# Ten row buffers instead of six, later residual loads, and four smaller edits in a fused RWKV and mixture-of-experts kernel

**Profile.** One profiled execution on the slowest core, in us unless ns is written; L12 is line 12 of the kernel. 1 busy time (PEld: TensorE's weight loads), 2 busy tenths in 40 slices (PEclk: granted clock), 3 DMA queues, 4 the chain that ended last, 5 costly groups with the idle time before them and its releaser, 6 DMA issues.

```text
span 316.0 us, 5261 instructions
## 1 busy us (share of the span) xinstructions
PE 284.4 (90%) x1713; PEld 233.2 (74%) x1713; DVE 228.5 (72%) x533; ACT 143.4 (45%) x221; POOL 157.0 (50%) x168
## 2 busy tenths in 40 slices
PE   0899989999979996799999999999999999999920
PEld 0433434448979995688888999999999999999810
DVE  3877999874859994637779587599796679721495
ACT  1983769336553460283282643724623225232321
POOL 5403778878778774877425322434423324334500
PEclk9999999999999999599999999999999999999975
DMA  7999536483699644566323222795316997659662
GB/s 239 427 401 406 194 121 217 173 254 114 199 270 387 217 158 154 168 202 219 105 72 119 87 68 71 239 279 172 107 53 222 391 400 275 209 176 314 233 193 79
DMA packets 40308, 66.23 MB, mean 210 GB/s; under 512 B 5072, under 2 KB 32208, under 8 KB 40144
## 3 DMA queue, kind: packets, MB, share of 16 engines
q1 hardware_dynamic: 29632, 36.15, 34.9%
q0 software_dynamic: 6528, 18.36, 15.7%
q10 hardware_dynamic: 4112, 11.30, 10.2%
HBM read 42.55 MB, written 23.23 MB: 208 GB/s over the span
## 4 chain that ended last, share of the span: by engine, by line
PE 59%; POOL 17%; issue 9%; DMA 6%; DVE 6%; ACT 1%; POOLq 0%; DVEq 0%; ACTq 0%
PE ps L764 53%; POOL x_rows L515 17%; DMA x_rows<-wgu,place 4%; PE ps L856 4%; PE ps L774 2%; DMA wgu<-x_in 1%; DVE late L1363 1%; DMA y_tok<-arena 1%; DVE late L1302 1%; DVE late L1312 1%; DVE wgu L1000 0%; DVE arena L1047 0%; POOL wgu L504 0%; DVE late L1373 0%; DVE late L1375 0%
## 5 line engine op out<-in xcount | busy, mean ns | idle before, releaser
L764 PE MATMUL ps<-arena,wgu 128*128 128x128 f32 (+1 forms) x1024 | 133.6, 288 | 0.0
L764 PEld LDWEIGHTS ps<-arena,wgu 128*128 128x128 f32 x1024 | 126.0, 192 | 3.1
L515 POOL DMA_INDIRECT x_rows<-wgu,place x64 | 73.4, 1147 | 32.1 <-issue 16.2
L526 POOL DMA_INDIRECT y_tok<-arena x48 | 49.5, 1031 | 74.9 <-ACT arena L661 53.2
L764 PE MATMUL ps<-wdn,arena 128*128 128x256 f32 (+1 forms) x288 | 69.9, 387 | 6.5 <-ACT arena L661 4.7
L1214 DVE TENSOR_TENSOR arena<-arena,ps 128x512 f32<-128x512 f32 x36 | 24.7, 687 | 55.4 <-ACT arena L654 31.5
L764 PEld LDWEIGHTS ps<-wdn,arena 128*128 128x128 f32 x288 | 53.7, 194 | 13.4 <-issue 5.1
L764 PE MATMUL ps<-arena 128*128 128x512 f32 x96 | 43.3, 600 | 1.6 <-DVE arena L1047 1.6
L526 POOL DMA_INDIRECT y_tok<-late,arena x24 | 26.0, 1084 | 28.0 <-ACT late L661 22.8
L661 ACT COPY arena<-ps 128x512 f32<-128x512 f32 x22 | 12.9, 586 | 58.1 <-PE ps L764 43.4
L654 ACT ACTIVATE arena<-ps 128x512 f32<-128x512 f32 x36 | 21.6, 600 | 27.1 <-PE ps L764 27.0
(11 more groups left out here) (150 smaller groups left out, 291.8 us busy)
## 6 DMA issues: line engine op xcount, KB each, us to landing
wgu<-wgu_in ACTq DMA_DIRECT2D x20, 512.0 KB, 6.3
arena<-x_rows SPq DMA_DIRECT2D x72, 136.0 KB, 2.9
kv<-y_tok SPq DMA_DIRECT2D x14, 512.0 KB, 6.0
wdn<-wd_in SPq DMA_DIRECT2D x1, 4096.0 KB, 18.9
wgu<-wgu_in SPq DMA_DIRECT2D x2, 2048.0 KB, 25.8
x_rows<-zeros SPq DMA_DIRECT2D x16, 136.0 KB, 1.8
wgu<-x_in SPq DMA_DIRECT2D x4, 512.0 KB, 6.0
arena<-x_in SPq DMA_DIRECT2D x8, 256.0 KB, 7.2
```

Source lines behind the costliest of these rows:

```text
L515: pool.indirect_dma_start(out=x_rows, in_=x_row[:, t, :], in_offset=None, out_offset=bass.IndirectOffsetOnAxis(ap=place[:, t, s:s + 1], ax ...
L526: pool.indirect_dma_start(out=y_tok, in_=y_at[slot_of(i)][:, j, :], in_offset=None, out_offset=bass.IndirectOffsetOnAxis(ap=send_at[:, i, ...
L764: ins = nc.tensor.matmul(dst, lhsT(c), rhs(c), start=(c == 0), stop=(c == C - 1))
```

**Timings so far.**

| | before |
|---|---|
| median of 3 runs | 317.69 us (317.04 to 318.13) |
| profiled execution, time | 317.72 us |
| its span | 316.0 us |
| granted TensorE clock, mean | 0.97 |
| TensorE busy | 284.4 us (90%) |
| VectorE busy | 228.5 us (72%) |
| ScalarE busy | 143.4 us (45%) |
| GpSimd busy | 157.0 us (50%) |
| moved by DMA | 66.23 MB, 210 GB/s |

**Task.**

```python
xn = layernorm(x)                                  # x: 4 x 512 x 256, f32
s = rwkv(xn)   # k, v, r = three projections of shifted mixes of xn; a scan over 512 steps; times Wo
def ffn(x):
    xt = x.reshape(-1, 256)                        # 2048 tokens
    probs = softmax(xt @ w_router.T)               # 16 experts
    top_w, top_e = top_k(probs, 4)
    top_w = top_w / sum(abs(top_w))
    for e in range(16):
        coeff = sum(where(top_e == e, top_w, 0))
        h = silu(xt @ w_gate[e]) * (xt @ w_up[e])
        out += coeff * (h @ w_down[e])
x = x + s * silu(ffn(xn))
```

**Patch.** The buffers of y become ten: the four parts of `xre`, which later hold the rows of x for the residual, serve too. The loads of these rows move from unit 8 to unit 27 of SyncE's queue, behind the scatters that read the buffers. ScalarE loads the weights of overflow units from 36 on only in the units that run (before, two units ahead), and the wait for them and the counts behind it go. TensorE starts with 24 transposes of the identity. The sums of group 6 come before gate 4, and the last group is loaded with two transfers instead of four.

```diff
--- before.py
+++ after.py
@@ -20,8 +20,8 @@
 MORE = 3 * 16
 FIRST = NEED + 2
 ROW = D + E
-SLOTS = 6
-WIDE = 3 * SLOTS
+SLOTS = 10
+WIDE = 2 * SLOTS
 JUNK = 1 + ROWS
 NP = NEED + MORE // 2
 BLOCKS = (NP - FIRST) // 2
@@ -30,6 +30,7 @@
 IDLE_ROW = E * PLACE + LEVELS * P
 ODD = 2 * E * PLACE
 GROUPS = T // 2
+UNTIL_X = 24
 LN_EPS = 1e-5
 NEG_INF = -1e38
 AHEAD_MAX = 34.5
@@ -131,7 +132,7 @@
         late = sb("late", [P, LATE])
         acc = late[:, :].rearrange("p (q n) -> p q n", q=RINGS)
         lgT = vT[0:E, 1, :].rearrange("e (b s) -> e b s", b=BATCH)
-        y_at = [ysb[:, 0], ysb[:, 1]] + [acc[:, q].rearrange("p (j n) -> p j n", j=2) for q in range(RINGS)]
+        y_at = [ysb[:, 0], ysb[:, 1]] + [a[:, q].rearrange("p (j n) -> p j n", j=2) for a in (acc, xre) for q in range(RINGS)]
         assert len(y_at) == SLOTS
         scr_of = [not_first]
         scr_at, scr_end = [0], [x_at]
@@ -228,7 +229,7 @@
         wkv_ready = sem("wkv_ready")
         dve_step, pool_step = sem("dve_step"), sem("pool_step")
         y_in = [sem(f"y_in{i}") for i in range(RINGS)]
-        y_last_in = [sem(f"y_last_in{i}") for i in range(4)]
+        y_last_in = [sem(f"y_last_in{i}") for i in range(2)]
         xre_in = [sem(f"xre_in{i}") for i in range(RINGS)]
         out_stored = [sem(f"out_stored{i}") for i in range(RINGS)]
         acc_ready, silu_ready, s_psum, s_ready, res_ready = (
@@ -417,14 +418,15 @@
                     sp.wait_ge(more_known, 1)
                     once_more = again(sp)
                     all_sent = sp.value_load(used[0:1, 3:4], min_val=32 * (FIRST - WIDE) // 2, max_val=32 * NP // 2)
+            XRE_AT = WIDE + 7
             Y_AT = {24: 0, 25: 1, 26: 2, 29: 3, 30: 4}
             for i in range(XG, NEED):
                 if i == E:
                     sp.wait_ge(tiles_out, T)
                 load(i)
-                if i == E // 2:
-                    sp.wait_ge(proj_out, BATCH * 3 * C)
+                if i == XRE_AT:
                     for m in range(RINGS):
+                        sp.wait_ge(y_out[2 + RINGS + m], sent_before(WIDE, 2 + RINGS + m))
                         load_x(m)
                 if i in Y_AT:
                     rows_ready(E if Y_AT[i] < 3 else E * 3 // 2)
@@ -448,9 +450,7 @@
             for par in range(2):
                 sp.wait_ge(y_out[par], all_sent)
             for j in range(2):
-                for n in range(2):
-                    k = slice(2 * n, 2 * n + 2)
-                    sp.dma_start(y_ring(q)[:, j, k], y_groups[:, 2 * last + j, k]).then_inc(y_last_in[2 * j + n], 16)
+                sp.dma_start(y_ring(q)[:, j], y_groups[:, 2 * last + j]).then_inc(y_last_in[j], 16)
             for m in range(4, 7):
                 store(m)
             for j in range(2):
@@ -680,8 +680,8 @@
                     silu_acc(SILU_AT[i])
                 if MORE_AT <= i < MORE_AT + 4:
                     load_experts(NEED + i - MORE_AT)
-                elif NEED + 4 <= i + 2 < NP:
-                    load_experts(i + 2)
+                elif i >= NEED + 4:
+                    load_experts(i)
                 if i == 2:
                     act.wait_ge(more_known, 1)
                 if i == E // 2:
@@ -737,7 +737,6 @@
                     act.wait_ge(slots_known, 1)
                     blocks = units_used(act)
                     once_more = again(act)
-                    loads = [act.value_load(used[0:1, n:n + 1], min_val=32, max_val=32 * (NP - NEED) // 4) for n in (11, 7)]
                 if i < FIRST - 1:
                     end(i)
             optional_from(FIRST)
@@ -747,7 +746,7 @@
                 if len(SILU_AT) <= n < GROUPS - 1:
                     silu_acc(n)
             for n in range(4):
-                act.wait_ge(more_loaded[n], loads[n // 2])
+                act.wait_ge(more_loaded[n], 32)
             for j in range(2):
                 act.wait_ge(acc_ready, GROUPS + j)
                 a = acc[:, (GROUPS - 1) % RINGS, j * D:(j + 1) * D]
@@ -790,6 +789,8 @@
                 ins.then_inc(logits_ready, 1)
 
             pe.wait_ge(consts, N_CONSTS)
+            for n in range(UNTIL_X):
+                nc.tensor.transpose(ps[:, B_R, 0:P], ident[:, :], ident[:, :])
             transpose_xn(0)
             transpose_xn(1)
             pe.wait_ge(route_in, 16 * 2)
@@ -1182,18 +1183,12 @@
 
             def slots_done():
 
-                half, a, b, c = used[:, 0:1], used[:, 9:10], used[:, 10:11], endi
+                half = used[:, 0:1]
                 link(V.tensor_scalar(endf, spill_end[0:1, E - 1:E], 1.0 / P, float(2 * NEED + 3), ALU.mult, ALU.add))
                 link(V.tensor_scalar(endi, endf, float(2 * FIRST), None, ALU.max))
                 link(V.tensor_scalar(half, endi, 2, None, ALU.logical_shift_right))
                 V.tensor_scalar(used[:, 1:2], half, 2, -4, ALU.mult, ALU.add)
-                V.tensor_scalar(used[:, 3:4], half, 32, 32 * (WIDE // SLOTS - WIDE // 2), ALU.mult, ALU.add)
-                link(V.tensor_scalar(a, half, -(NEED // 2 - 1), None, ALU.add))
-                link(V.tensor_scalar(b, a, 1, None, ALU.logical_shift_right))
-                link(V.tensor_scalar(c, half, -(NEED // 2 - 2), None, ALU.add))
-                link(V.tensor_scalar(c, c, 1, None, ALU.logical_shift_right))
-                V.tensor_scalar(used[:, 11:12], c, (NP - NEED) // 4, 32, ALU.min, ALU.mult)
-                V.tensor_scalar(used[:, 7:8], b, 32, None, ALU.mult).then_inc(slots_known, 1)
+                V.tensor_scalar(used[:, 3:4], half, 32, 32 * (WIDE // SLOTS - WIDE // 2), ALU.mult, ALU.add).then_inc(slots_known, 1)
 
             mixed(2, 0)
             rows_beyond()
@@ -1341,8 +1336,8 @@
             hidden(low + 2, FIRST % 2)
             hidden(low + 3, (FIRST - 1) % 2)
             summed(5)
+            summed(6)
             gated(4)
-            summed(6)
             gated(5)
             gated(6)
 
@@ -1354,8 +1349,8 @@
                 t = 2 * last + j
                 a = acc[:, q, j * D:(j + 1) * D]
                 for k in slots:
-                    if k % 2 == 0:
-                        dve.wait_ge(y_last_in[2 * j + k // 2], 16)
+                    if k == 0:
+                        dve.wait_ge(y_last_in[j], 16)
                     y = y4[:, k, (2 * q + j) * D:(2 * q + j + 1) * D]
                     if k == 0:
                         ins = V.tensor_scalar(a, y, coef4[:, t, 0:1], None, ALU.mult)
```

**After the run.** Change in run time: -2.9%.

| | before | changed |
|---|---|---|
| median | 317.91 us (317.04 to 318.20) | 308.81 us (307.73 to 309.38) |
| ratio, 95% interval | 1 | 0.9714 (0.9681 to 0.9748) |
| profiled execution: time, span | 317.72 us, 316.0 us | 307.73 us, 306.0 us |
| granted clock, mean | 0.97 | 0.985 |
| TensorE busy | 284.4 us | 282.4 us |

The kernel is 9.1 us faster by the medians; the two profiled executions are 10.0 us apart, and the changed one is the fastest of its four. Executions of one kernel differ by up to 2 us; the part on the early transposes shows one thing that varies between them.

A forecast was written before the change was run, and what follows sets the result against it. TensorE was taken to bound the kernel from 128 to 298 us. Terms 4.3 + 2.7 + 1.0 + 1.2 = 9.2 us gave 317.7 to 308.5, plus 0.3 us not passed on: 308.8 us, 8 times in 10 between 305.8 and 312.0.

The forecast's parts named there:

- the forecast's four terms: Sum over the kernel: 4.3 us idle time, 2.7 us clock, 1.0 us head, 1.2 us end and weight loads; 9.2 us.
- the full buffers of y: Near 125 us: with ten buffers ScalarE's copy of y starts about 123.1 us; 4.3 of TensorE's 4.74 us idle time go.
- The clock behind the gap: The 8 us after the gap near 125 us: average clock 0.66 cost 2.7 us, which goes too.
- The prediction's step from an idle time of about 0.4 us to a clock of 1.00: After the gap near 125 us: a pause of about 0.4 us should leave the clock at 1.00, so 2.7 us go.
- The head: First routing product, 3.49 us against 1.82 for the next: early transposes save up to 1.7 us, counted as 1.0 us.
- the sum of group 6 in VectorE's idle time: At the end: the sum fills VectorE's 3.48 us idle before gate 4; last group's loads soon hold it again; 1.0 us.
- the four weight loads that were left out: At the end: four weight loads no longer issued free the DMA engines; 0.2 us.
- The way to a slower time: Residual loads at unit 27 starve TensorE, dropping its clock once; idle time at 125 us only moves; about 322 us; slower 0.03.

**Why the prediction was right in its time and wrong in two of its terms.**

The forecast was 308.8 us and the median 308.81 us. That they agree so closely is partly luck: between the two profiled executions the forecast's four terms, 9.2 us in sum, came to 10.0 us, by the medians the kernel gained 9.1 us, and at the end two errors cancelled.

**The main cause: the full buffers of y.** The prediction said that ScalarE's copy of y could not start for want of a buffer, that TensorE idled for it, and that this would go. It was: before, the copy waited for the landing of the first scatter of y. With the ten buffers and the later residual loads alone the kernel took 310.75 us against 317.78 us, 7.0 us of the 9.1 us. TensorE's idle time there fell from 4.74 to 0.51 us in that run and to 0.45 us in the changed kernel. The forecast of 4.3 us for the idle time measured 4.28 us between the two profiled executions.

**The clock behind the gap.** The prediction took 2.7 us for the work at 0.66 of the clock behind the pause, and measured was 2.59 us. That the pause is the cause was shown with the six buffers kept: when 48 transposes of the identity filled it, the clock behind it stayed at 1.00, the stretch from the down product to the transposes behind it took 3.53 us in place of 6.12 us, and the kernel was faster by 1.0 us (0.3 to 1.6) although its wait for the buffers was still there. With 32 transposes, which left 1.74 us of idle time, the median hardly moved (0.9982, interval 0.9950 to 1.0014). All twelve executions with 48 transposes had a mean clock of 0.982 to 0.985 over the kernel, seventeen of the kernel before 0.970 to 0.976. The prediction's step from an idle time of about 0.4 us to a clock of 1.00 was right: 0.45 us were left in the changed kernel, and the clock was 1.00.

**The head: right in direction, not a constant.** The prediction counted 1.0 us for the 24 early transposes. In the profiled execution the first scatter of x came 1.84 us sooner, and all of it reached the end. But without these transposes the changed kernel took 309.34 us against 308.81 us, 0.5 us more, and added to the buffers alone they gave 310.46 against 310.75 us, with ratios to the kernel before of 0.9792 and 0.9767 and intervals that overlap. One reason stands in the traces: in one execution with the transposes the clock fell to 0.59 at 14 us, and the first routing product took 3.19 us, in another it stayed at 1.00 and took 1.88 us, with the same work ahead of it. The changed kernel with the old end shows two kinds of executions in its times as well: four at a mean clock of 0.986 to 0.987 took 307.8 to 308.3 us, two at 0.982 to 0.983 took 309.3 to 309.5 us; where these two lost their clock isn't recorded. The 24 transposes themselves took 4.16, 4.78 and 4.56 us in three profiled executions whose heads are the same (the changed kernel, the changed kernel with the old end, and the buffers with early transposes); at the rate of the 48 in the gap, which took 5.40 us at a clock of 1.00, they would have taken 2.7 us, an estimate. So each time the start ran in part at the lower level, and not equally long. That this length varies agrees with the Trainium skill, "TensorE: Matmul & The Clock Gate", its Part 1 on the clock gate, which calls it run-variable. The missed point is that one trace of before can't tell how often a warmed clock lasts through a stretch in which TensorE works only in pieces.

**The end: the step that failed.** The prediction gave 1.0 us to the sum of group 6 in VectorE's idle time and 0.2 us to the four weight loads that were left out. With the old order and the four small loads put back the kernel took 308.10 us, no longer than the changed one, and VectorE reached the last group at 297.44 us in place of 297.40 us: the filled idle time only came back as a wait of 3.06 us for the last group's rows. The gain came from the weight loads, whose price of 0.2 us was too small. They put 2 MB on the DMA engines shortly before the last scatters of y, and with them these landed after 3.9 us (median), without them after 2.6 us; ScalarE's last copies of y waited 2.69 us for such a landing, and the copies of s stand behind them in its order. With the loads 12.77 us passed from the last products to the last group, in the kernel before 12.12 us; without them 11.04 us. By the medians of two kernels without early transposes the loads were worth 1.4 us (310.75 us with them, 309.34 us with the loads gone and the new end). The row that would have told it stood in the trace of before: ScalarE's last pair of copies idled 2.32 us for the scatter.

```profile
296.08 0.65 ACT L710 COPY arena<-ps 128x256 f32<-128x256 f32 x2 [2.32 <-DMA y_tok<-arena]
```

The two errors cancelled: 1.2 us were forecast for the end, and 0.89 + 0.37 = 1.26 us came between the two profiled executions. Of these the 0.37 us behind VectorE's first work on the last group are no gain of the change at the end: this distance was 8.97 us before and 8.60 us in the changed kernel, but also 8.5 us with the ten buffers alone, where the loads and the end are the old ones.

**The way to a slower time didn't come.** The residual loads in the row loads' queue at unit 27 starved nobody: from the transposes behind the gap to the last products TensorE was busy without a break, and that stretch took 160.6 us in both kernels.

**What stays open.** The medians give 1.0 us for the filled gap where the timeline gives 2.1 us at the transposes (2.59 less the 0.5 us of the later copy). Part of this may be that the clock behind the gap was read in one of the slower-clocked executions of the kernel before, at a mean of 0.97: of the seventeen, seven at 0.970 to 0.972 had a median of 317.83 us, and ten at 0.975 to 0.976 one of 316.68 us. Where the ten kept more of their clock isn't recorded. Whether the new order of the sums with four small last loads would save time wasn't tried.

**What to carry to other kernels.**

When a deep queue of one kind of work stands in front of another in an engine that works in order, give the producer as many buffers as it fills in that time; here four more, taken from space that is needed only later, were worth 2.2% with the slow stretch behind the gap. Price a gap of TensorE with the slow stretch behind it, and look which landing the last copies wait for: bytes that nobody uses cost time when they share the DMA engines with a transfer on the path. Before idle time is filled, ask what waits behind it.

**What the runs showed of the hardware.**

- A pause of 4.74 us dropped TensorE's clock (0.66 over the 8 us behind it), pauses of 0.37 to 0.53 us never did in five profiles, and one of 1.74 us didn't in the execution that was profiled.
- The granted clock in the windows misses the start: before, TensorE is at 1.00 from 9 to 18 us, while a product took 3.49 us that took 1.82 us a little later. One of these windows (stretch, length, busy us of TensorE, of its weight loads, of VectorE, ScalarE and GpSimd, then the clock, the DMA share and GB/s):

```profile
14.00:16.00 2.00, 2.00 (x4) 0.42 (x4) 1.64 (x6) 2.00 (x5) 1.05 (x1) 1.00 0.80 344
```

  With early transposes ahead of it, in the execution whose first product took 3.19 us, the windows did show the slow stretch (0.59 and 0.56).
- The median landing of the last ten or twelve scatters of y was 3.6 to 4.1 us in five profiles with four more loads of 512 KB near them, and 2.6 to 2.7 us in three without.
- ScalarE stood still for 2.15 to 2.51 us between its last copy of y and its first copy of s in every profile (2.35 us before, 2.29 us changed), and the copy came 2.9 us behind the start of its product in the changed kernel (286.17 to 289.03 us), where such a copy in the middle of the kernel came 1.9 us behind (123.86 to 125.79 us). The profile names TensorE in some executions and "issue" in others; between the two there is the end of the branches for overflow units. What it is was not tested.
